# Cross-attention over a long context: the context becomes the standing operand of the value product, and the softmax is divided later

### What is the reference?

```python
x = x + xattn(layernorm(x), context)   # the change is in here
x = x + causal_self_attention(layernorm(x))
x = x + ffn(layernorm(x))              # with weights of three levels

def xattn(x, context, Wq, Wk, Wv, Wo, bo):
    q = (x @ Wq)        # (16, 64, 8 * 64)
    k = (context @ Wk)  # (16, 1601, 8 * 64)
    v = (context @ Wv)
    attn = softmax(einsum('bhnd,bhmd->bhnm', q, k) * 64 ** -0.5)
    out = einsum('bhnm,bhmd->bhnd', attn, v)
    return out.reshape(b, n, 512) @ Wo + bo
```

### Which lines change?

In `pv` the context tile is now the operand that is loaded as weights, and the probabilities move: six matmuls of 512 columns a tile in place of twelve of 256 or 258. The result has the context's features on the partitions, so it comes as `turn_acc` had left it, and `normalise` and `turn_acc` are gone. It is written to two of four banks, by turns from batch to batch, and is not yet divided. VectorE adds the tiles of the probabilities up (`add_p`, 12 adds a batch), ScalarE and VectorE split this sum, four matmuls with ones and zeros (`sides`) sum it over the partitions and spread it (`sums`), VectorE inverts it (`invert`), and `take_heads` multiplies by it.

```diff
 
         qs_hi, qs_lo = (t[:, 1, 0, :].rearrange("p (j r) -> p j r", j=NJ) for t in (acc_hi, acc_lo))
         prob = sb("prob", [P, 2, NT, NQ])
-        acc_n = prob[:, :, NT - 2:NT, :].rearrange("p a t q -> p a (t q)").rearrange("p a (j d) -> p a j d", j=NJ)
+        sum_hi, sum_lo = (t[:, :, KD - 1, :] for t in (acc_hi, acc_lo))
+        p_sum = sb("p_sum", [P, NQ])
         pt_hi = sb("pt_hi", [P, 4, NQ], F32R)
         pt_lo = sb("pt_lo", [P, 4, NQ], F32R)
         top = sb("top", [P, NQ])
         row_top = sb("row_top", [P, NJ])
-        rinv = sb("rinv", [P, 2, NJ])
+        rinv = sb("rinv", [P, NJ, 2, S])
 
         stats = sb("stats", [P, RT, 6])
         mv = sb("mv", [P, RT, 2])
...
                 act.activation(qp_hi[:, :, k, :].rearrange("p b (j h r) -> p h j b r", j=NJ, h=2)[:, h],
                                from_[:, :].rearrange("p (j b r) -> p j b r", j=NJ, b=2), ACT.Copy).then_inc(qp_hi_ok, 1)
 
-            def normalise(b, par):
-                for j in (0, 1):
-                    act.wait_ge(rinv_ok, b * NJ + (j + 1))
-                    act.activation(acc_n[:, par, j, :], acc_ps[j][:, 0:D], ACT.Copy, scale=rinv[:, par, j:j + 1]
-                                   ).then_inc(acc_n_act, 1)
-
-            def split_acc(b, par, k, from_):
-                act.wait_ge(acc_turned, b * KD + (k + 1))
-                act.activation(acc_hi[:, par, k, :], from_[:, :], ACT.Copy).then_inc(acc_hi_ok, 1)
+            def split_sum(b, par):
+                act.wait_ge(added, b * NA + NA)
+                act.activation(sum_hi[:, par, :], p_sum[:, :], ACT.Copy).then_inc(sum_hi_ok, 1)
+
+            def split_acc(b, par, k):
+                act.wait_ge(pv_ok, b * NT + NT)
+                if k == KD - 1:
+                    act.wait_ge(sums_ok, b + 1)
+                act.activation(acc_hi[:, par, k, :], acc_ps[2 * par + k][:, :], ACT.Copy).then_inc(acc_hi_ok, 1)
 
             def heads_in(p):
 
...
                         exps(b + 1, 1 - par, t + 2 - NT)
                         split_p(b + 1, 1 - par, t + 2 - NT)
                     if t in (1, 2) and not starts(b):
-                        split_acc(b - 1, 1 - par, t - 1, move_ps)
+                        split_acc(b - 1, 1 - par, t - 1)
+                    if t == NT - 1:
+                        split_sum(b, par)
                     if more and t in (2, 5, 8, 9):
                         split_t(b + 2, (2, 5, 8, 9).index(t), True)
                     if t in (3, 4):
...
                 dve.tensor_tensor(prob[0:n, par, t, :], prob[0:n, par, t, :], max_ps[0:n, :], ALU.subtract
                                   ).then_inc(shift_ok, 1)
 
-            def normalise(b, par):
-                for j in range(NJ):
-                    if j < NJ - 1:
-                        dve.wait_ge(acc_ok, b * (NJ - 1) + (j + 1))
-                    else:
-                        dve.wait_ge(pv_ok, b * NT + NT)
-                    dve.reciprocal(rinv[:, par, j:j + 1], acc_ps[j][:, D:D + 1]).then_inc(rinv_ok, 1)
-                    if j >= 2:
-                        dve.wait_ge(rinv_ok, b * NJ + (j + 1))
-                        dve.tensor_scalar(acc_n[:, par, j, :], acc_ps[j][:, 0:D], rinv[:, par, j:j + 1], None, ALU.mult
-                                          ).then_inc(acc_n_dve, 1)
+            def add_p(b, par, t):
+                n = cols(t)
+                dve.wait_ge(exp_ok, b * NT + (t + 1))
+                if t > 1:
+                    dve.wait_ge(added, b * NA + (t - 1))
+                elif not starts(b):
+                    dve.wait_ge(sum_lo_ok, b)
+                dve.tensor_tensor(p_sum[0:n, :], prob[0:n, par, 0, :] if t == 1 else p_sum[0:n, :], prob[0:n, par, t, :],
+                                  ALU.add).then_inc(added, 1)
+
+            def split_sum(b, par):
+                dve.wait_ge(sum_hi_ok, b + 1)
+                dve.tensor_tensor(sum_lo[:, par, :], p_sum[:, :], sum_hi[:, par, :].bitcast(F32), ALU.subtract
+                                  ).then_inc(sum_lo_ok, 1)
+
+            def invert(b, par):
+                dve.wait_ge(sums_ok, b + 1)
+                dve.reciprocal(rinv[:, :, par, :], move_ps[:, 0:NJ * S].rearrange("p (j r) -> p j r", j=NJ)
+                               ).then_inc(rinv_ok, 1)
 
             def place_q(pair):
 
...
                 return dve.tensor_tensor(lo, from_[:, :].rearrange("p (j b r) -> p j b r", j=NJ, b=2), hi.bitcast(F32),
                                          ALU.subtract)
 
-            def split_acc(b, par, k, from_):
+            def split_acc(b, par, k):
                 dve.wait_ge(acc_hi_ok, b * KD + (k + 1))
-                dve.tensor_tensor(acc_lo[:, par, k, :], from_[:, :], acc_hi[:, par, k, :].bitcast(F32),
+                dve.tensor_tensor(acc_lo[:, par, k, :], acc_ps[2 * par + k][:, :], acc_hi[:, par, k, :].bitcast(F32),
                                   ALU.subtract).then_inc(acc_lo_ok, 1)
 
             def take_heads(pair, m, from_):
 
                 dve.wait_ge(ot_ok, pair * 2 + (m + 1))
+                dve.wait_ge(rinv_ok, pair * 2 + 2)
                 for h in range(2):
                     rows = slice(h * DH, (h + 1) * DH)
-                    dve.tensor_scalar(heads[rows, 2 * m:2 * m + 2, bass.ds(pair * 2 * S, 2 * S)]
+                    dve.tensor_tensor(heads[rows, 2 * m:2 * m + 2, bass.ds(pair * 2 * S, 2 * S)]
                                       .rearrange("p j (b q) -> p j b q", b=2),
-                                      from_[rows, :, :, h * S:(h + 1) * S], 1.0, None,
+                                      from_[rows, :, :, h * S:(h + 1) * S], rinv[rows, 2 * m:2 * m + 2, :, :],
                                       ALU.mult).then_inc(heads_ok, 1)
 
             def heads_in(p):
...
 
                 more_n = not (last and par == 1)
                 for t in range(NT):
-                    if t == 0 and not starts(b):
-                        normalise(b - 1, 1 - par)
                     if more_n and par == 0 and t == 9:
                         row_max(b + 1)
                     for kind, x, y, i in pieces(par, t, more, last):
...
                     elif more_n:
                         shift(b + 1, 1 - par, t + 3 - NT)
                     if t in (1, 2) and not starts(b):
-                        split_acc(b - 1, 1 - par, t - 1, move_ps)
+                        split_acc(b - 1, 1 - par, t - 1)
+                    if t == 0 and not starts(b):
+                        split_sum(b - 1, 1 - par)
+                    if t == 2 and not starts(b):
+                        invert(b - 1, 1 - par)
+                    if t < NT - 1:
+                        add_p(b, par, t + 1)
                     if par == 0 and t in (4, 5) and not starts(b):
                         take_heads(pair - 1, t - 4, move_pair)
                     if par == 0 and t == 6 and more:
...
                 batch(i * 2 + 3, 1, i + 1, True)
             batch(NB - 2, 0, PAIRS - 1, False, True)
             batch(NB - 1, 1, PAIRS - 1, False, True)
-            normalise(NB - 1, 1)
+            split_sum(NB - 1, 1)
 
             def weights_q(n):
 
...
             for o in range(KD):
                 dve.tensor_scalar(bias_k2[:, o, :], own2[:, :], bias_qkv[:, 1, o:o + 1], None, ALU.mult).then_inc(biask_ok, 1)
             weights_q(0)
-            split_acc(NB - 1, 1, 0, move_ps)
-            split_acc(NB - 1, 1, 1, max_ps)
+            split_acc(NB - 1, 1, 0)
+            split_acc(NB - 1, 1, 1)
+            invert(NB - 1, 1)
             add_cross(0, y_first)
             statistics(0, "1", 0, x_a)
             normalise_rows(0, "1", 0, x_a, xn_a)
...
                     if t == lo:
                         pe.wait_ge(n_lo_ok, b * NG + (g + 1))
                 pe.wait_ge(pt_lo_ok, b * NT + (t + 1))
-                parts = ((pt_hi, cn_hi, DA), (pt_lo, cn_hi, DA), (pt_hi, cn_lo, D))
-                for j in range(NJ):
-                    if t == 0 and not starts(b):
-                        if j < 2:
-                            pe.wait_ge(acc_n_act, b * 2 + (j - 1))
-                        else:
-                            pe.wait_ge(acc_n_dve, b * 2 + (j - 3))
-                    for i, (p_t, c_n, w) in enumerate(parts):
-                        last = pe.matmul(acc_ps[j][:, 0:w], p_t[0:n, h, j * P:(j + 1) * P], c_n[0:n, t, 0:w],
+                if t == 0 and more_than_one(b):
+                    pe.wait_ge(acc_lo_ok, (b - 1) * KD)
+                for k in range(KD):
+                    for i, (c_n, p_t) in enumerate(((cn_hi, pt_hi), (cn_hi, pt_lo), (cn_lo, pt_hi))):
+                        last = pe.matmul(acc_ps[2 * par + k][:, :], c_n[0:n, t, k * P:(k + 1) * P], p_t[0:n, h, :],
                                          start=(t == 0 and i == 0), stop=(t == NT - 1 and i == 2), skip_group_check=True)
-                    if t == NT - 1 and j < NJ - 1:
-                        last.then_inc(acc_ok, 1)
                 last.then_inc(pv_ok, 1)
 
```

(71 more changed lines are left out.)

### Where does the old version spend its time?

The page is one execution under the profiler, slowest core; times in us unless marked ns, Lnnn a source line. Parts: engine busy times, 40 slices in busy tenths (PEclk is TensorE's granted clock), DMA queues, the critical chain, the costliest instruction groups (busy, mean ns, idle before and its releaser), DMA issues.

```text
span 892.9 us, 16567 instructions
## 1 busy us (share of the span) xinstructions
PE 819.3 (92%) x5746; PEld 705.8 (79%) x5746; DVE 488.4 (55%) x907; ACT 595.2 (67%) x976; POOL 531.1 (59%) x379
## 2 busy tenths in 40 slices
PE   5899999999999999999999999999999787787875
PEld 2668888888888888888888988898889776575663
DVE  5335645554555455545554565455455575576653
ACT  3367777768776786767777777777776765446633
POOL 3267777767685867687767776767775861211100
PEclk9799999999999999999999999999999999898976
DMA  7122312222221313131313131322222300000000
GB/s 244 48 73 75 101 56 94 75 75 74 75 88 59 97 55 118 46 115 44 110 36 111 50 100 47 100 65 82 73 71 98 121 30 2 1 7 6 12 13 12
DMA packets 51234, 61.57 MB, mean 69 GB/s; under 512 B 6897, under 2 KB 37889, under 8 KB 51201
## 3 DMA queue, kind: packets, MB, share of 16 engines
q1 hardware_dynamic: 51200, 61.13, 22.2%
HBM read 60.07 MB, written 1.05 MB: 68 GB/s over the span
## 4 chain that ended last, share of the span: by engine, by line
PE 80%; DVE 10%; issue 4%; ACT 3%; POOL 2%; DMA 1%; DVEq 0%; SPq 0%; POOLq 0%; ACTq 0%
PE low L1226 32%; PE high L1260 29%; PE low L1213 2%; PE low L1280 2%; PE high L1348 2%; PE high L1443 2%; PE low L1271 2%; PE low L1388 1%; PE low L1242 1%; DVE nmax_a L1035 1%; DVE prob L848 1%; PE low L1416 1%; PE low L1471 1%; PE high L1503 1%; DVE qp_lo L873 1%
## 5 line engine op out<-in xcount | busy, mean ns | idle before, releaser
L460 POOL TENSOR_TENSOR pt_lo<-prob,pt_hi 128x512 fp32r<-128x512 f32 (+1 forms) x208 | 270.2, 1300 | 181.0 <-ACT pt_hi L599 180.4
L1260 PE MATMUL high<-cn_hi,pt_hi 128*128 128x258 f32 (+1 forms) x832 | 241.8, 291 | 7.7 <-POOL pt_lo L460 5.1
L835 DVE TENSOR_TENSOR top<-low,top 128x512 f32<-128x512 f32 (+1 forms) x176 | 121.6, 691 | 208.6 <-ACT prob L587 208.5
L1260 PE MATMUL high<-cn_lo,pt_hi 128*128 128x256 f32 (+1 forms) x832 | 234.6, 282 | 0.0
L1260 PE MATMUL high<-cn_hi,pt_lo 128*128 128x258 f32 (+1 forms) x832 | 234.3, 282 | 0.0
L587 ACT ACTIVATE prob<-low 128x512 f32<-128x512 f32 x192 | 114.9, 599 | 143.6 <-PE low L1226 138.5
L1260 PEld LDWEIGHTS high<-cn_hi,pt_hi 128*128 128x128 f32 (+1 forms) x832 | 157.5, 189 | 19.9 <-POOL pt_lo L460 6.2
L1260 PEld LDWEIGHTS high<-cn_hi,pt_lo 128*128 128x128 f32 (+1 forms) x832 | 157.7, 190 | 4.6
L1260 PEld LDWEIGHTS high<-cn_lo,pt_hi 128*128 128x128 f32 (+1 forms) x832 | 157.6, 189 | 0.0
L848 DVE TENSOR_TENSOR prob<-prob,low 128x512 f32<-128x512 f32 (+1 forms) x208 | 140.6, 677 | 2.3 <-PE low L1242 2.3
L599 ACT ACTIVATE pt_hi<-prob 128x512 fp32r<-128x512 f32 (+1 forms) x208 | 131.7, 633 | 13.6 <-PE high L1260 4.6
(11 more groups left out here) (188 smaller groups left out, 998.3 us busy)
## 6 DMA issues: line engine op xcount, KB each, us to landing
raw_t<-in_ctx_t SPq DMA_DIRECT2D x48, 512.0 KB, 3.6
raw_n<-in_ctx_nat SPq DMA_DIRECT2D x48, 512.0 KB, 3.8
raw_t<-in_ctx_t SPq DMA_DIRECT2D x16, 65.0 KB, 1.9
raw_n<-in_ctx_nat SPq DMA_DIRECT2D x16, 65.0 KB
xs<-in_x SPq DMA_DIRECT2D x2, 512.0 KB, 4.1
prob<-in_w_gate SPq DMA_DIRECT2D x1, 1024.0 KB, 4.8
prob<-in_w_up SPq DMA_DIRECT2D x1, 1024.0 KB, 6.0
prob<-in_w_down SPq DMA_DIRECT2D x1, 1024.0 KB, 5.3
```

The costliest lines, as they stand in the source:

```text
L460: pool.tensor_tensor(pt_lo[0:n, at, :], prob[0:n, par, t, :], pt_hi[0:n, at, :].bitcast(F32), ALU.subtract).then_inc(pt_lo_ok, 1)
L835: dve.tensor_tensor(top[0:n, :], from_[0:n, :], prob[0:n, par, 0, :] if u == 1 else top[0:n, :], ALU.max).then_inc(bank_free, 1)
L1260: last = pe.matmul(acc_ps[j][:, 0:w], p_t[0:n, h, j * P:(j + 1) * P], c_n[0:n, t, 0:w], start=(t == 0 and i == 0), stop=(t == NT - 1 and i ...
```

### How long did it take before?

| what | value |
| --- | --- |
| time, median of 3 | 889.03 us |
| the profiled execution, its own time | 894.6 us |
| its span | 892.9 us |
| busy over the span: PE, weight loads, DVE, ACT, POOL | 92%, 79%, 55%, 67%, 59% |
| window 392 to 438 us, 46 us of the batch loop: PE, DVE, ACT, POOL busy | 45.82, 26.07, 33.30, 34.91 us |
| the same for 300 to 346 us | 45.91, 24.90, 32.95, 33.38 us |
| granted TensorE clock in both windows | 1.00 of full |
| share of the chain that ended last: PE, DVE, issue, ACT, POOL | 80%, 10%, 4%, 3%, 2% |
| two batches of the loop (a shift at 338.51 us and its like at 423.84 us) | 85.33 us |
| POOL low part of the probabilities, 128x512 (208 times) | 1300 ns each |
| POOL low part of the context, 128x1024, within 300 to 484 us | 2205 and 2212 ns each |
| DVE shift, 128x512, one input in PSUM | 677 ns each |

### What was expected?

TensorE's sequence, or an engine that begins to hold it up, was taken to bound the batch loop. 889 us, less 15 for the shorter sequence, plus 5 for VectorE and GpSimd bursts, gave 879 us, range 867 to 898.

### Did it help?

The edit cost 6.0% of the run time.

The kernel after took 946.53 us, median of 4 runs (942.35 to 951.76), beside 890.9 us of the kernel before on the same chip (888.8 to 894.08): a ratio of 1.0602, 95% interval 1.0565 to 1.0639. It is 6% slower: 54 us by the ratio, 56 by the medians.

A forecast was written before the change was run, and what follows sets the result against it.

The forecast's parts named there:

- TensorE's own sequence gets shorter by 15 us: Batch loop, TensorE: second transposition gone, four sum matmuls added, net 11 us; with 4 us from the product, 15 us.
- The shared time of GpSimd's 31 us and 8 us of adds fits into a batch of 42.7, so bursts cost only some 5 us: Batch loop, VectorE beside GpSimd: 39 us on what they share fits; bursts cost TensorE perhaps 0.3 us a batch, 5 in all.
- the two weight splits of 3078 and 1226 ns: Kernel before: same-size subtraction with both inputs in SBUF took either time; the longer was read as waiting for GpSimd.
- The sums cost TensorE 0.5 us a batch: TensorE, each batch: the sums come back as four 256-column matmuls, 0.5 us, leaving net 0.7 us gained.
- The strongest way to the other side: Waits hold up VectorE and GpSimd, shift and low parts late; batch grows 1 us net, about 905 us; slower 0.24.
- TensorE at full clock: Batch loop: TensorE busy 98 to 100% of each 46 us window at full clock.

### Why was the prediction wrong?

The forecast was 879 us, faster; measured were 946.53 us, outside the range of 867 to 898.

**The main cause: VectorE's twelve adds a batch wait for GpSimd.** Both inputs of an add lie in SBUF, as do those of GpSimd's subtractions, and one of the two waits: an add took 1529 ns on average where the same add with one input in PSUM took 680, and each of the 138 adds over 0.7 us ended 0.55 us after a GpSimd subtraction. The adds alone, put into the kernel before, made it 5.9% slower (947.21 beside 894.1 us), as much as the whole change did: what else the change brought, a gain and a new wait of some 14 us each, cancels. With one add a batch kept, the kernel after stood at 1.002 of the kernel before; with all twelve, but one input of each in PSUM, at 1.015. So of the 52 us that eleven adds cost, about 41 are waits between the two engines and 11 the length of the adds.

The Trainium skill has this in "SBUF — State Buffer", section "Who interferes with whom": a VectorE instruction with two SBUF inputs contends with a GpSimd instruction that reads SBUF, and one with at most one SBUF input, outside the modes that use both of its ports, does not. The traces agree: 1529 ns against 680.

Step by step:

- *TensorE's own sequence gets shorter by 15 us* (a second transposition gone, four sum matmuls added, a few us from the product): right. With one add a batch and the sums one tile later, the kernel ran 14 us under the kernel before (880.11 beside 893.73 us). By the distance between the turns of the running maximum (TensorE transposes it once a batch), over 15 batches, a batch of this kernel is 41.08 us long (58.9 to 675.1 us), of the kernel before 42.23 (57.3 to 690.7 us).
- *The shared time of GpSimd's 31 us and 8 us of adds fits into a batch of 42.7, so bursts cost only some 5 us*: this is the step that failed. I had read the contention, rightly, from the two weight splits of 3078 and 1226 ns, and then counted only how long GpSimd and the adds occupy what they share. But the waiting engine stands still: VectorE takes its instructions one after another, so an add that waits keeps back the running maximum, the shift and the heads behind it. Behind the longest add, of 8.74 us, the next VectorE instruction began only at its end, and TensorE stood 5.72 us for a running maximum. The adds took 12 x 1.53, 18 us of VectorE a batch, not 8. VectorE's busy time went from 26.07 to 42.58 us of a 46 us window, and TensorE's waits followed: for heads 12.8 us in all and for the split sum 12.0, where it had none, for shifts 15.4 instead of 7.1, for maxima before the scores 9.3 instead of 1.0. The right sum was VectorE's: 23 to 24 us of a 42.2 us batch before (24.90 and 26.07 us of 46), and 18 of adds, make 41 to 42 us without what else is new there: a full engine.
- *What else is new on VectorE* had no term at all. The reciprocal is now over 256 columns and takes 1748 ns, where the kernel before took 155 ns for each of four columns; with a copy in its place the kernel took 933.19 us, 15 us less by the ratios. These 15 us are not on top of the adds' 52: with one add a batch, and the reciprocal in place, the kernel still had the whole forecast gain, so the reciprocal costs time where the adds have filled VectorE.
- *The sums cost TensorE 0.5 us a batch*: their matmuls do, but I left out what they wait for. The split of the sum has both inputs in SBUF as well, took 1.5 us on average in the kernel with one add, and TensorE stood 1.0 us a batch before the sums. That took back the whole gain of 14 us.
- *The strongest way to the other side* was that waits of VectorE and GpSimd make a batch 1 us longer net, with 905 us: the right mechanism, sized at about a third of what it cost, as the batch grew by 2.75 us (44.98 - 42.23). It too was a small term laid on TensorE's sum, and not a full VectorE.
- *TensorE at full clock* was taken from the kernel before for the whole loop. In the kernel after the granted clock was 0.50 for 20 us of it, which cost at most 10 us by estimate.

In the loop, per batch, from the distances between the turns of the maximum: 42.23 us before; 1.15 less by the sequence (41.08); 1.05 more by the wait for the split of the sum (42.13 with one add); 0.74 more by the length of the adds (42.87 with the PSUM input); 2.11 more by their waits (44.98, the kernel after).

What stays open: where TensorE loses the 0.74 us a batch, 11 us in the loop, to adds that do not wait at all is shown in part at most. No single wait of TensorE grew by as much. But in that kernel the granted clock was 0.50 in three stretches of the loop of 3.4 us each, and in the kernel with one add in none, which makes up to 5 us by estimate. In the same way up to 5 of the 41 us of waits can be time at the lower clock. Nor was it separated how much of the 41 us comes from GpSimd being held up (its busy time rose from 531.1 to 593.3 us) and how much from VectorE; the list of waits has VectorE's side far ahead.

### What carries over to other kernels?

Before giving VectorE more work beside a busy GpSimd, look at where both of its inputs lie: with one in PSUM an add cost its length here (0.68 us), with both in SBUF its length and often the rest of what GpSimd was doing (1.53 us on average), and everything behind it in VectorE's queue paid. Sum the new queue of an engine with its waits, and with each new instruction's own duration, before judging from its busy share that it has room. And a result that a matmul needs across the partitions should be asked for a tile later than it can be ready: one line moved was worth 14 us in the kernel with one add a batch; with all twelve it wasn't tried.

### What did the runs show of the hardware?

An add can wait for more than one GpSimd instruction. The longest add in the kernel after took 8741 ns; VectorE's timeline there:

```profile
89.38 8.74 DVE L864 TENSOR_TENSOR p_sum<-p_sum,prob 128x512 f32<-128x512 f32 x1
98.05 0.41 DVE L880 TENSOR_SCALAR acc_hi<-heads 128x512 fp32r<-128x512 f32 x1
```

and GpSimd's:

```profile
89.30 1.29 POOL L466 TENSOR_TENSOR pt_lo<-prob,pt_hi 128x512 fp32r<-128x512 f32 x1
90.55 2.20 POOL L453 TENSOR_TENSOR ct_lo<-raw_t,ct_hi 128x1024 fp32r<-128x1024 f32 x1
92.70 2.56 POOL L466 TENSOR_TENSOR pt_lo<-prob,pt_hi 128x512 fp32r<-128x512 f32 x2
95.22 2.36 POOL L460 TENSOR_TENSOR cn_lo<-raw_n,cn_hi 128x1024 fp32r<-128x1024 f32 x1
```

Five GpSimd instructions run back to back from 89.30 to 97.58 us, each begun while the add was already waiting, except the first; the add ends 0.54 us after the last. Elsewhere an add came in between two: one that began at 409.29 us ended at 410.92, and the GpSimd split that began at 410.32 took 2.66 us instead of 2.20. So such a wait can last a whole busy stretch of GpSimd, and not only one instruction of it.
